# Two reciprocals placed ahead of the mask addition that follows a mixing, in the second cross attention of an 8-core decoder kernel

**Profile.** One profiled execution on the slowest core, in us unless ns is written; L12 is line 12 of the kernel. 1 busy time (PEld: TensorE's weight loads), 2 busy tenths in 40 slices (PEclk: granted clock), 3 DMA queues, 4 the chain that ended last, 5 costly groups with the idle time before them and its releaser, 6 DMA issues.

```text
span 206.0 us, 5078 instructions; the slowest of 8 cores (204.2 to 206.0 us)
## 1 busy us (share of the span) xinstructions
PE 194.6 (94%) x2089; PEld 162.3 (79%) x2089; DVE 134.6 (65%) x331; ACT 119.8 (58%) x279; POOL 33.5 (16%) x41
## 2 busy tenths in 40 slices
PE   6499998999999999999998999998999999999994
PEld 5396876787998879878676998766789878888883
DVE  2359979968775045876765543864574788977771
ACT  3023899856541745113251538964859999888870
POOL 6003015440720000000020003866000000000000
PEclk9889999999999999999999999999999999999999
DMA  6999999959135085455999999700062999910000
GB/s 117 278 328 318 337 265 384 318 205 345 65 95 210 3 265 201 145 194 184 328 318 291 342 324 383 248 3 5 0 207 68 307 310 321 359 70 0 3 2 22
DMA packets 7302, 42.08 MB, mean 204 GB/s; under 512 B 936, under 2 KB 1536, under 8 KB 2928
## 3 DMA queue, kind: packets, MB, share of 16 engines
q1 hardware_dynamic: 6992, 41.30, 60.3%
q10 hardware_dynamic: 288, 0.48, 0.9%
HBM read 41.66 MB, written 0.11 MB: 203 GB/s over the span
## 4 chain that ended last, share of the span: by engine, by line
PE 73%; DMA 10%; DVE 8%; POOL 2%; ACT 2%; issue 2%; SPq 2%; DVEq 0%
PE bank L197 50%; DMA ring<-w_wv 10%; PE bank L1273 7%; PE bank L1274 3%; PE bank L1200 2%; PE bank L199 2%; PE bank L928 2%; PE bank L200 2%; PE bank L201 2%; SPq L231 2%; POOL p L277 2%; PE bank L886 1%; ACT split L303 1%; DVE X L707 1%; PE bank L1277 1%
## 5 line engine op out<-in xcount | busy, mean ns | idle before, releaser
L197 PE MATMUL bank<-xT,ring 128*64 128x112 f32 x1008 | 53.0, 264 | 3.1 <-DMA ring<-w_qk 2.8
L197 PEld LDWEIGHTS bank<-xT,ring 128*64 128x64 f32 x1008 | 50.1, 140 | 6.2 <-DMA ring<-w_qk 3.0
L1273 PE MATMUL bank<-split,qz 128*112 128x512 f32 x56 | 20.6, 405 | 0.0
L507 ACT ACTIVATE hT<-bank,cb_sb 128x112 f32<-128x112 f32 x64 | 17.1, 346 | 0.0
L197 PE MATMUL bank<-ring,hT 128*64 128x256 f32 (+2 forms) x120 | 16.3, 381 | 0.1
L277 POOL TENSOR_TENSOR p<-p,rs 112x375 f32<-112x375 f32 x16 | 12.6, 811 | 22.8 <-DVE rs L803 22.8
L835 DVE TENSOR_TENSOR hl<-hT,qz 128x448 fp32r<-128x448 f32 x16 | 10.0, 623 | 9.5 <-ACT qz L513 9.5
L1274 PE MATMUL bank<-split,hl 128*112 128x256 f32 x56 | 15.7, 280 | 0.0
L928 PE MATMUL bank<-ident 128*128 128x128 f32 x84 | 12.8, 305 | 1.6 <-POOL ident L243 1.6
L928 PEld LDWEIGHTS bank<-ident 128*128 128x128 f32 x84 | 11.6, 216 | 2.7 <-POOL ident L243 1.6
L197 PEld LDWEIGHTS bank<-ring,hT 128*64 128x64 f32 (+2 forms) x120 | 9.7, 136 | 4.3 <-DVEq L709 0.5
(11 more groups left out here) (237 smaller groups left out, 383.8 us busy)
## 6 DMA issues: line engine op xcount, KB each, us to landing
ring<-w_e SPq DMA_DIRECT2D x10, 1024.0 KB, 9.1
late<-w_e SPq DMA_DIRECT2D x6, 1024.0 KB, 13.0
ring<-w_gu SPq DMA_DIRECT2D x4, 1024.0 KB, 6.9
ring<-w_f SPq DMA_DIRECT2D x3, 1024.0 KB, 6.7
ring<-w_wq SPq DMA_DIRECT2D x2, 1024.0 KB, 12.9
ring<-w_w SPq DMA_DIRECT2D x2, 1024.0 KB, 19.3
ring<-w_dn SPq DMA_DIRECT2D x4, 512.0 KB, 6.3
ring<-w_qk SPq DMA_DIRECT2D x2, 512.0 KB, 8.7
```

The costliest lines, as they stand in the source:

```text
L197: return nc.tensor.matmul(o, left, right, start=start, stop=stop)
L507: ins = A(hT[:, e % 2, f, :], ps[2 + 2 * (e % 2) + f // 4][:, (f % 4) * T:(f % 4 + 1) * T], ACT.Gelu, bias=cb[:, b:b + 1])
L1273: nc.tensor.matmul(at[0:T, :].rearrange("p (w d) -> p w d", w=2), hh[:, e % 2, f, :], both, start=f == 0, stop=False)
```

**Starting point.**

| what | value |
|---|---|
| time, median of 3 runs | 208.1 us (207.53 to 208.25) |
| time of the profiled execution | 207.85 us |
| span of its slowest core | 206.0 us (all cores 204.2 to 206.0) |
| TensorE matmul busy | 194.6 us, 94% |
| VectorE busy | 134.6 us, 65% |
| ScalarE busy | 119.8 us, 58% |
| GpSimd busy | 33.5 us, 16% |
| TensorE busy, 129 to 135, 135 to 140, 140 to 145 us | 5.71, 4.71, 4.17 us |
| granted TensorE clock in these stretches | 1.00 |

**Reference program.**

```python
    xn = layer_norm(x, ln_g, ln_b)
    cn = layer_norm(context, cln_g, cln_b)
    q = (xn @ Wq).reshape(b, n, HEADS, DIM_HEAD).transpose(0, 2, 1, 3) * scale
    kv = cn @ Wkv
    k, v = jnp.split(kv, 2, axis=-1)
    sim = jnp.einsum('bhid,bjd->bhij', q, k) + mask[:, None, :, :]
    attn = jax.nn.softmax(sim, axis=-1)
    out = jnp.einsum('bhij,bjd->bhid', attn, v)
    out = out.transpose(0, 2, 1, 3).reshape(b, n, INNER) @ Wout
    h = xn @ W1
    val, gate = jnp.split(h, 2, axis=-1)
    out = out + jax.nn.silu(gate) * val @ W2
    return out
```

**Modification.** With `h` equal to 6 and to 10 VectorE takes the reciprocals of heads `h + 2` and `h + 3` ahead of the mask addition of head `h + 4`, and no longer behind it. With `h` equal to 14 neither was done before, nor is it now. The other reciprocals keep their places, and the number of instructions is the same.

```diff
--- before.py
+++ after.py
@@ -811,9 +811,12 @@
                 e_lengths(0, 2)
                 e_shift(3)
                 for h in range(H):
+                    behind_mix = h % 4 == 2 and h > 4
+                    if behind_mix and h + 4 < H:
+                        e_lengths(h + 2, h + 4)
                     if h + 4 < H:
                         e_shift(h + 4)
-                    if h % 2 == 0 and h + 4 < H:
+                    if not behind_mix and h % 2 == 0 and h + 4 < H:
                         e_lengths(h + 2, h + 4)
                     if h in (H - 4, H - 3):
                         e_lengths(h + 2, h + 3)
```

**Outcome.** Faster: a run takes 0.54% less time than it did.

The changed kernel takes 0.9946 of the time before (95% interval 0.9927 to 0.9964). From the 208.1 us of before that is 207.0 us, 1.1 us less. In some executions of every kernel the cores of a die had a lower granted clock and took some per cent longer; these executions are left out of all times and ratios here, and such cores out of all stretches.

What follows compares the result with a forecast made beforehand. The prediction took TensorE to set the stage's pace, left by the chain of waits only where transposes wait for GpSimd's division. Gains of 0.29 + 0.64 = 0.93 us bring 208.1 to 207.2 us, range 206.8 to 207.8.

Steps and rivals of the forecast that it cites:

- That GpSimd was what TensorE waited for: Transposes of heads 8 and 12: TensorE, busy almost without a break, has to wait there for GpSimd's division, 0.29 and 0.64 us.
- The forecast of when GpSimd can start: Divisions from heads 8 and 12: near 134.25 instead of 135.56 and 138.95 instead of 140.34, 1.3 and 1.4 us earlier.
- That the reciprocal fits into VectorE's idle time: VectorE after each mixing, idle 1.27 us: the moved reciprocal ends 0.7 us or more before the scores, not holding the addition.
- That the order on VectorE brings nothing by itself: Mask additions on VectorE: no gain counted for their new order, only TensorE's waits for GpSimd, 0.29 + 0.64 us.
- The first term, 0.29 us: Transpose of head 8, first place: TensorE's 0.29 us wait for GpSimd is the gain there.
- The second term, 0.64 us: Transpose of head 12, second place: TensorE's 0.64 us wait for GpSimd is the gain there.
- that a copy becomes the next wait: In the stage: part of the gain may be lost to a VectorE or ScalarE copy; time within 0.3% given 0.29.
- That the gain reaches the end: Output projection behind the stage: TensorE has no gap for 5.17 us, so the shift of 0.93 us should carry through.
- The way to be slower: Second place: a late exponential holds reciprocal and addition, some 0.3 us in each of two places, 208.7 us; slower 0.03.

**Why the prediction was right.**

**That GpSimd was what TensorE waited for: right, and this is the main cause.** The gain of 1.1 us comes from GpSimd's divisions, which start earlier because the reciprocals that they need no longer stand behind a mask addition in VectorE's program. The prediction took the wait from two rows in which the transposes of heads 8 and 12 begin behind an idle TensorE, released by GpSimd's division. Two stretches of TensorE show it: the first from the scores of head 10 to those of head 14, the second from there to the output projection. They took 4.78 and 5.62 us in the kernel before and 4.18 and 5.02 in the changed one. With VectorE in the changed order but GpSimd held until the mask addition behind each mixing had been counted, they took 4.76 and 5.60 us. The whole kernel took 1.0015 of the time before (0.9976 to 1.0054), where the change alone takes 0.9946. With GpSimd held one addition longer it started 0.64 us later than in the kernel before, and the first stretch took 5.42 us, 0.64 more. So TensorE follows GpSimd's start one for one in that direction. The forecast of when GpSimd can start held as well: 1.3 us earlier in the first place. GpSimd started head 8 1.35 us behind the start of the scores of head 10 in the kernel before, and 0.01 us behind it in the changed one (core 3: 132.27 + 2 x 0.78 = 133.83 us against 133.82).

The Trainium skill ("Trainium Architecture — The Big Picture", "Inside one NeuronCore") says that each engine runs its own instruction stream and that the engines meet only through semaphores. The trace agrees: in the kernel before GpSimd stood idle 1.32 us for a reciprocal of 0.16 us whose input was ready, only because another instruction stood ahead of it in VectorE's stream.

**That the reciprocal fits into VectorE's idle time: right, with less room than forecast in the second place.** It was expected to be done 0.7 us or more before the scores. In the changed kernel the reciprocal of the first place starts at 133.53 us on core 3, and behind it VectorE is idle 0.76 us until the scores release the addition. In the second place the gap left is 0.29 us, because TensorE came to the scores sooner: with the reciprocals moved in the second place alone it is 0.76 us there too. No addition was held up in either.

**That the order on VectorE brings nothing by itself: right.** The prediction gave it no share. With another reciprocal put between the two additions, where the moved one had stood, the kernel kept its gain (ratio 0.9952, 0.9921 to 0.9982), and the second addition started 0.66 us behind the first with it and without it.

**The first term, 0.29 us, was mis-sized: the first place gave 0.60.** The prediction put the gain of each place at TensorE's idle time there. With the reciprocals moved in the first place alone, its stretch fell from 4.78 to 4.18 us and the other stayed at 5.62. The 0.29 was read from TensorE's matmul row, where idle time counts only from the end of the last matmul. The weight load row of the kernel before, core 5, showed more (start us, us, what; in brackets the idle time before it):

```profile
136.42 0.40 PEld L1200 LDWEIGHTS bank<-ident,p 112*125 112x125 f32 x3 [0.62 <-POOL p L277]
...
137.19 0.40 PEld L1200 LDWEIGHTS bank<-ident,p 112*125 112x125 f32 x3 [0.17 <-POOL p L277]
```

Transposes that wait for nothing begin while the scores ahead of them are still running. In the changed kernel, core 3, those of head 8 start 135.58 - 135.17 = 0.41 us behind the scores of head 12. In the kernel before, core 5, they started 136.42 - 135.56 = 0.86 us behind them, which is 0.45 us lost, not 0.29. Nor was the wait over then: head 9 followed head 8 by 137.19 - 136.42 = 0.77 us, since GpSimd gives out a head every 0.79 us (1.58 for two), with a wait of 0.17 us on the weight loads and none on the matmuls. In the changed kernel head 9 follows by 136.24 - 135.58 = 0.66 us. That makes 0.11 us more, and another 0.03 to the mixing, which starts 0.51 us behind head 9 before and 0.48 after: 0.45 + 0.11 + 0.03 = 0.59 us.

The Trainium skill ("TensorE: Matmul & The Clock Gate", "Back-to-back issue gap") says that in a real kernel the spacing of matmuls is set by the weight loads and the matmuls together, pipelined. These rows agree: neither row alone gives the 0.59 us. The idle time is 0.29 us on the matmuls and 0.62 + 0.17 = 0.79 on the weight loads, and the loss lies between.

**The second term, 0.64 us, came out at 0.60, by luck: two errors met.** Moved in the second place alone, the reciprocals brought its stretch from 5.62 to 5.02 us. The matmul row was too small a measure here too: in the kernel before, the transposes of head 12 had 0.64 us and those of head 13 another 0.19 us of wait. Against that, what the prediction had named as a risk, that a copy becomes the next wait, came true. In the changed kernel the transposes of head 13 wait 0.32 us for VectorE's copy of head 11:

```profile
140.24 0.55 PE L1203 MATMUL bank<-ident,p 112*125 112x112 f32 x3 [0.32 <-DVE p1T L825]
```

This row is from the kernel with the second place alone, core 3, and the changed kernel has the same 0.32. How much would be gained without that wait was not tried.

**That the gain reaches the end: right.** From GpSimd's first division to the end the eight cores took 78.9 to 79.0 us before and 77.7 to 77.8 after. TensorE works without a gap for the 5.17 us of output projection behind the stage, before and after. The sum forecast was 0.93 us, the trace has 0.60 + 0.60 = 1.20 in the stage, and the measured ratio says 1.1 us: 207.0 us, where 207.2 was forecast. With 0.60 us for both terms the forecast would have been 206.9 us, so the stated range of 206.8 to 207.8 held in spite of the first term.

**The way to be slower did not occur.** It was that the reciprocal, waiting for a late exponential, would hold up the addition. The reciprocal did wait on VectorE for ScalarE's exponential, 0.35 and 0.42 us in the two places, but within idle time both times: the scores came still later.

**What to carry to other kernels.**

When an engine stands at a wait, look behind it in its own program for short work whose input is ready and for which another engine idles; that work can go ahead of the wait if it will be done before the wait ends. To price a wait of TensorE, compare start-to-start spacings with those of the same work where nothing waits, and look at the weight load row beside the matmul row: the idle time of the matmul row was half of what the first wait cost here, and that of the weight load row more than it. For gains below the spread of one execution, measure from a fixed point of the trace, not from the start of the span.

**What the hardware showed beyond that.**

A wait of TensorE about 0.65 us longer cost more than itself. With GpSimd held one addition longer, TensorE waited 1.28 to 1.29 us at the transposes of head 12, where it had waited 0.64 us in the kernel before with its clock at 1.00. On three of the eight cores the clock stayed at 1.00, and the stretch from the scores of head 14 to the output projection took 6.25 to 6.28 us (5.62 before). On the other five the granted clock fell behind the wait (a mean of 0.58 and 0.57 in two windows of 2 us on core 0), and the stretch took 7.58 to 7.85 us. The kernels before and after had no such fall on any core between 127 and 150 us. As the metric is the slowest core, the kernel paid for it each time: its four times are 210.9 to 212.4 us, 1.5% above the kernel before by the ratio, against 0.6% from the waits alone (0.64 + 0.64 = 1.28 of 208.1 us). Why the fall came on some cores only is left open.
